# Attention scores from float16 pairs of q and k packed by head, with one TensorE program for all layers

### What does this kernel compute?

```python
x = x + self_attention(layernorm(x))           # rope on q and k, ALiBi bias
x = x + cross_attention(layernorm(x), ctx)     # k and v from ctx, with biases
x = x + msa(layernorm(x) * ln1_w + ln1_b)      # plain self-attention
x = x + moe_mlp(layernorm(x) * ln2_w + ln2_b)  # top-1 of 8 experts, hidden 512
# each attention:
q, k, v = split_heads(seen @ w_q), split_heads(kv_seen @ w_k), split_heads(kv_seen @ w_v)
out = merge_heads(softmax(q @ k.T / sqrt(8)) @ v) @ w_o
```

### What does the change do?

q and k are scaled by 16 (in the weights and biases) and each is written as a sum of two float16 numbers: the large part by ScalarE, the rest by VectorE (`split`). Four transfers a step pack them by head: the 32 rows of a group hold the eight features of one head in four combinations of large and small parts, so that one float16 matmul over 32 rows gives the scores of one head, 64 columns. `partial` thus has 16 matmuls of 64 columns where it had four of 256. The two copies of `apart` hold k and q side by side; the pick matrix of the ALiBi bias is scaled by 256 and the exponential's scale divided by it. The transfer that clears `slots` is issued ahead of those of q and k. In layer 0 the rope writes float32 to `qk32`, from which both parts are taken.

TensorE's program no longer differs by layer (except for the ALiBi bias): the weights of the current layer are copied to `wqkv_now`, the context lies in `seen` beside the transposed rows, and a register selects what is read. TensorE's steps are: 8 written out, a loop of 10, 2 written out, a loop of 28, 6 written out; the other engines keep their loops. Semaphores, order of columns in the weights and a few waits change to fit.

```diff
 SCALE = HD ** -0.5
+QK_SCALE = 16.0
 EXPERTS, HID = 8, 512
...
-        ctxT = sb("ctxT", [P, 2, COLS])
         wqkv = sb("wqkv", [P, LAYERS, 3, DIM])
+        wqkv_now = sb("wqkv_now", [P, 3, DIM])
         wo = sb("wo", [P, LAYERS, DIM])
...
         xn = sb("xn", [P, TPU, DIM])
-        xT = sb("xT", [P, COLS])
+        seen = sb("seen", [P, 3, COLS])
+        seen_flat = seen[:, :, :].rearrange("p a c -> p (a c)")
...
         rope_b = sb("rope_b", [P, 2 * COLS])
-        qkT = sb("qkT", [P, 2, 2, COLS])
-        apart = sb("apart", [P, 2, 2, SLOTS, COLS])
+        qk32 = sb("qk32", [P, 2 * COLS])
+        split = sb("split", [P, 2, 4, COLS], F16)
+        apart = sb("apart", [P, 2, SLOTS, 2, COLS], F16)
...
-        w1_parts = apart[:, :, :, :, :].rearrange("p a i h c -> p (a i h c)").bitcast(F16)
+        w1_parts = whole("w1_parts", [P, 2 * EXPERTS * HID], F16)
         w1_hi, w1_lo = (w1_parts[:, k * EXPERTS * HID:(k + 1) * EXPERTS * HID] for k in range(2))
...
             cv = ins["ctx"].rearrange("p (u c) -> u p c", c=COLS)
-            for u in (0, 1):
-                sp.dma_start(ctxT[:, u, :], cv[u]).then_inc(ctx_in[u], 16)
             cleared = slots.rearrange("(n t p) d -> n p t d", p=P, t=CLEAR)
-            sp.wait_ge(setup_pool, 4)
+            sp.wait_ge(setup_pool, 3)
             def step(N, G, F, C, V, B, O, par):
+                if F is not None and F.least > 1:
+                    sp.wait_ge(p_s, 2 * F.n - 1)
+                if N is not None:
+                    sp.dma_start(cleared[N.n], zero[:, None, :].broadcast_to([P, CLEAR, DIM + 1])).then_inc(zeroed, 16)
                 if F is not None:
                     f = F.n
-                    sp.wait_ge(a_qk if F.layer else d_qk, f + 1 - (UNITS if F.layer else 0))
-                    for s in range(SLOTS):
-                        sp.dma_start(apart[s::SLOTS, par, :, s, :], qkT[s::SLOTS, par, :, :]).then_inc(apart_in[par], 16)
-                if N is not None and N.layer == 1 and N.least > UNITS + 1:
+                    for part, of in enumerate((slice(0, 4, 2), slice(0, 4, 3), slice(1, 3), slice(1, 4, 2))):
+                        if part == 0:
+                            sp.wait_ge(a_qk, f + 1)
+                        elif part == 1:
+                            sp.wait_ge(m1_free if F.layer else d_lo, f + 1)
+                        sp.dma_start(apart[part::4, par, :, :, :], split[:, par, of, :]).then_inc(apart_in[par], 16)
+                if N is not None and N.layer == 1:
                     sp.wait_ge(p_v, N.n - 1)
-                    sp.dma_start(ctxT[:, par, :], cv[N.u]).then_inc(ctx_in[par], 16)
-                if N is not None:
-                    sp.dma_start(cleared[N.n], zero[:, None, :].broadcast_to([P, CLEAR, DIM + 1])).then_inc(zeroed, 16)
+                    sp.dma_start(seen[:, par, :], cv[N.u]).then_inc(ctx_in[par], 16)
...
                     alibi_of_keys()
+                if G is not None and G.layer and isinstance(G.u, int) and G.u == 0:
+                    pool.wait_ge(p_v, G.n)
+                    nc.gpsimd.tensor_copy(wqkv_now[:, :, :], wqkv[:, G.layer, :, :]).then_inc(w_now, 1)
...
                     act.wait_ge(p_pv, 2 * n + t - 1)
-                nc.scalar.activation(probT[:, t, :], kq_ps, ACT.Exp, scale=SCALE).then_inc(a_exp, 1)
+                nc.scalar.activation(probT[:, t, :], kq_ps, ACT.Exp, scale=SCALE / QK_SCALE ** 2).then_inc(a_exp, 1)
...
+            def large_qk(F, par):
+                f = F.n
+                if F.layer:
+                    act.wait_ge(p_qk, f + 1)
+                else:
+                    act.wait_ge(d_qk, f + 1)
+                if F.least > 1:
+                    act.wait_ge(p_s, 2 * f - 3)
+                if F.layer == 1:
+                    for i in range(2):
+                        last = nc.scalar.activation(split[:, par, 2 * i, :], m1[:, i * COLS:(i + 1) * COLS],
+                                                    ACT.Identity, bias=cols[:, i:i + 1])
+                else:
+                    last = nc.scalar.activation(split[:, par, 0::2, :], k_and_q(m1 if F.layer else qk32[:, :]), ACT.Copy)
+                last.then_inc(a_qk, 1)
             def step(N, G, F, C, V, B, O, par):
-                if F is not None and F.layer:
-                    f = F.n
-                    act.wait_ge(p_qk, f + 1)
-                    act.wait_ge(p_s, 2 * f - 1)
-                    if F.layer == 1:
-                        for i in range(2):
-                            last = nc.scalar.activation(qkT[:, par, i, :], m1[:, i * COLS:(i + 1) * COLS],
-                                                        ACT.Identity, bias=cols[:, i:i + 1])
-                    else:
-                        last = nc.scalar.activation(qkT[:, par, :, :].rearrange("p a c -> p (a c)"), m1, ACT.Copy)
-                    last.then_inc(a_qk, 1)
+                if F is not None:
+                    large_qk(F, par)
                 if V is not None:
...
                 if G is not None:
+                    if G.layer == 1:
+                        act.wait_ge(ctx_in[1 - par], 8 * (G.u - (1 - par)) + 16)
+                    if isinstance(G.u, int) and G.u == 0:
+                        act.wait_ge(w_now, G.layer + 1)
                     act.wait_ge(p_xT, G.n + 1)
-                    by_half = xT[:, :].rearrange("p (t b s) -> p b t s", t=TPU, b=2)
+                    by_half = seen[:, 2 if G.layer == 1 else 1 - par, :].rearrange("p (t b s) -> p b t s", t=TPU, b=2)
                     by_tile = m1[:, 0:COLS].rearrange("p (b t s) -> p b t s", t=TPU, b=2)
...
             nc.vector.tensor_scalar(own[:, :], const("pick")[:, 0:SEQ], -1.0, None, ALU.mult)
-            nc.vector.tensor_copy(pick16[:, :], const("pick")).then_inc(setup, 1)
+            nc.vector.tensor_scalar(pick16[:, :], const("pick"), QK_SCALE ** 2, None, ALU.mult).then_inc(setup, 1)
             def late_setup():
                 dve.wait_ge(w_in, 16 * WEIGHTS)
+                nc.vector.tensor_scalar(wqkv[:, :, 0:2, :], wqkv[:, :, 0:2, :], QK_SCALE, None, ALU.mult).then_inc(qk_scaled, 1)
+                dve.wait_ge(qk_scaled, 1)
+                nc.vector.tensor_copy(wqkv_now[:, :, :], wqkv[:, 0, :, :]).then_inc(w_now, 1)
+                nc.vector.tensor_scalar(cols[:, 0:2], cols[:, 0:2], QK_SCALE, None, ALU.mult)
                 exact = probT[:, 0, :].rearrange("p (h s) -> p h s", h=HEADS)
...
+            def small_qk(F, par):
+                dve.wait_ge(a_qk, F.n + 1)
+                if F.layer == 1:
+                    for i in range(2):
+                        last = nc.vector.scalar_tensor_tensor(
+                            out=split[:, par, 2 * i + 1, :], in0=m1[:, i * COLS:(i + 1) * COLS], scalar=cols[:, i:i + 1],
+                            in1=split[:, par, 2 * i, :], op0=ALU.add, op1=ALU.subtract)
+                else:
+                    last = nc.vector.tensor_tensor(split[:, par, 1::2, :], k_and_q(m1 if F.layer else qk32[:, :]),
+                                                   split[:, par, 0::2, :], ALU.subtract)
+                last.then_inc(m1_free if F.layer else d_lo, 1)
             def step(N, G, F, C, V, B, O, par):
...
                     nc.vector.tensor_tensor(blocks(rope_a[:, :]), blocks(m1), tab("cos"), ALU.mult).then_inc(d_rope, 1)
-                    nc.vector.stream_shuffle(rope_b[:, :], m1, [(p + 16) % 32 for p in range(32)]).then_inc(d_rope, 1)
-                    dve.wait_ge(d_rope, 3 * f + 2)
+                    nc.vector.stream_shuffle(rope_b[:, :], m1, [(p + 16) % 32 for p in range(32)]).then_inc(m1_free, 1)
+                    dve.wait_ge(m1_free, f + 1)
                     nc.vector.tensor_tensor(blocks(rope_b[:, :]), blocks(rope_b[:, :]), tab("sin"), ALU.mult).then_inc(d_rope, 1)
...
-                    dve.wait_ge(d_rope, 3 * f + 3)
-                    if F.least > 1:
-                        dve.wait_ge(p_s, 2 * f - 1)
-                    nc.vector.tensor_tensor(qkT[:, par, :, :].rearrange("p a c -> p (a c)"), rope_a[:, :], rope_b[:, :],
-                                            ALU.add).then_inc(d_qk, 1)
+                    dve.wait_ge(d_rope, 2 * f + 2)
+                    if F.least:
+                        dve.wait_ge(d_lo, f)
+                    nc.vector.tensor_tensor(qk32[:, :], rope_a[:, :], rope_b[:, :], ALU.add).then_inc(d_qk, 1)
+                if F is not None and F.layer:
+                    small_qk(F, par)
                 if C is not None:
                     maxima(C, 0)
+                if F is not None and F.layer == 0:
+                    small_qk(F, par)
                 if B is not None:
...
-                for bank in range(2):
-                    g = bank + 2 * later
-                    of = slice(32 * g, 32 * g + 32)
-                    for b in range(2):
-                        last = mm(ps[64 * b:64 * b + 64, bank * 512 + later * 256:bank * 512 + later * 256 + 256],
```

(72 more changed lines are left out.)

### Where does the old version spend its time?

One profiled execution on the slowest core, in us unless ns is written; L12 is line 12 of the kernel. 1 busy time (PEld: TensorE's weight loads), 2 busy tenths in 40 slices (PEclk: granted clock), 3 DMA queues, 4 the chain that ended last, 5 costly groups with the idle time before them and its releaser, 6 DMA issues.

```text
span 623.0 us, 27605 instructions
## 1 busy us (share of the span) xinstructions
PE 514.1 (83%) x11284; PEld 364.6 (59%) x11284; DVE 414.4 (67%) x1144; ACT 270.9 (43%) x482; POOL 185.9 (30%) x273
## 2 busy tenths in 40 slices
PE   2289999999999999999999999999765402999960
PEld 1135566666666766776677777776465401777750
DVE  5556777778756666777766666664667490899963
ACT  1023343443435444555455555555632101677740
POOL 4511112111121222221111111110128783576660
PEclk9999999999999999999999999999965555999995
DMA  9712111011112222222212212111001111222219
GB/s 277 296 35 62 44 51 61 30 59 38 53 49 68 75 81 79 76 76 76 63 52 68 69 53 69 59 59 33 7 2 34 42 34 44 57 74 70 70 52 269
DMA packets 56173, 44.66 MB, mean 72 GB/s; under 512 B 6704, under 2 KB 53552, under 8 KB 55840
## 3 DMA queue, kind: packets, MB, share of 16 engines
q1 hardware_dynamic: 53536, 34.66, 18.6%
q0 software_dynamic: 2272, 4.67, 2.1%
q10 hardware_dynamic: 288, 4.19, 1.6%
HBM read 14.64 MB, written 16.28 MB: 50 GB/s over the span
## 4 chain that ended last, share of the span: by engine, by line
PE 59%; DVE 11%; POOL 9%; issue 7%; DMA 6%; ACT 4%; SPq 3%; POOLq 0%; DVEq 0%; ACTq 0%
PE psum L842 19%; PE psum L905 8%; POOL slots L395 7%; PE psum L891 6%; PE psum L962 6%; PE psum L849 5%; DVE mrow L567 3%; PE psum L970 3%; DMA apart<-qkT 3%; PE psum L954 2%; PE psum L922 2%; PE psum L1061 2%; SPq L303 2%; DVE hs_lo L812 2%; ACT hs L526 2%
## 5 line engine op out<-in xcount | busy, mean ns | idle before, releaser
L567 DVE TENSOR_REDUCE mrow<-psum 128x16 bf16<-128x1024 f32 x96 | 117.5, 1224 | 109.1 <-PE psum L842 108.6
L430 ACT ACTIVATE probT<-psum 128x1024 f32<-128x1024 f32 x96 | 98.3, 1024 | 104.5 <-PE psum L891 104.5
L842 PE MATMUL psum<-apart,qkT 32*64 32x256 f32 x3072 | 135.3, 403 | 6.1 <-ACT probT L430 2.5
L891 PEld LDWEIGHTS psum<-own,mrow 64*64 64x64 bf16 x3072 | 56.0, 107 | 37.3 <-issue 37.3
L364 POOL TENSOR_TENSOR veps<-mom,eps 128x2 f32<-128x2 f32 x48 | 10.0, 208 | 220.7 <-DVE mom L598 220.7
L842 PEld LDWEIGHTS psum<-apart,qkT 32*64 32x64 f32 x3072 | 46.6, 131 | 42.8 <-issue 24.1
L905 PEld LDWEIGHTS psum<-probT,vb 128*18 128x18 f32 x3072 | 45.0, 97 | 38.5 <-issue 36.6
L891 PE MATMUL psum<-own,mrow 64*64 64x64 bf16 x3072 | 66.6, 194 | 0.0
L905 PE MATMUL psum<-probT,vb 128*18 128x64 f32 x3072 | 61.6, 221 | 1.7 <-ACT probT L430 1.7
L377 POOL TENSOR_TENSOR x<-x,rows 128x256 f32<-128x256 f32 (+1 forms) x32 | 24.3, 759 | 101.1 <-DVE xn L637 98.6
L962 PE MATMUL psum<-xT,wqkv 128*128 128x256 f32 x160 | 44.8, 396 | 2.5 <-ACT xT L466 2.5
(11 more groups left out here) (134 smaller groups left out, 968.5 us busy)
## 6 DMA issues: line engine op xcount, KB each, us to landing
apart<-qkT SPq DMA_DIRECT2D x192, 64.0 KB, 1.9
slots<-zero SPq DMA_DIRECT2D x48, 193.5 KB, 3.2
w<-in_w ACTq DMA_DIRECT2D x2, 2048.0 KB, 14.0
xs<-slots SPq DMA_DIRECT2D x39, 64.5 KB
ctxT<-in_ctx SPq DMA_DIRECT2D x16, 128.0 KB, 2.7
y<-results SPq DMA_DIRECT2D x4, 512.0 KB, 6.0
out_x<-y SPq DMA_DIRECT2D x4, 512.0 KB, 5.0
results<-ys,result_row POOLq DMA_INDIRECT x39
```

The lines of the kernel that those rows point to most:

```text
L430: nc.scalar.activation(probT[:, t, :], kq_ps, ACT.Exp, scale=SCALE).then_inc(a_exp, 1)
L567: nc.vector.tensor_reduce(mrow[:, t, :], qk_ps.rearrange("p (h s) -> p h s", h=HEADS), AX.X, ALU.max).then_inc(d_max, 1)
L842: last = mm(ps[64 * b:64 * b + 64, bank * 512 + later * 256:bank * 512 + later * 256 + 256], qkT[of, par, which, tok(t, b)], apart[of, par ...
L891: last = mm(kq_ps[of, h * SEQ:(h + 1) * SEQ], mrow[of, t, h:h + 1].broadcast_to([64, SEQ]), own[of, :], start=False, stop=True, skip_group ...
```

### What were the times without the change?

| what | value |
|---|---|
| time, median of 3 | 624.39 us (624.2 to 628.36) |
| profiled execution, its own time / its span | 624.87 us / 623.0 us |
| busy TensorE (matmul) / VectorE / ScalarE / GpSimd | 514.1 / 414.4 / 270.9 / 185.9 us |
| matmuls of the scores, L842 | 3072 records, 135.3 us busy |
| chain that ended last, TensorE's share | 59% (L842 alone 19%) |

### Did it help?

New time over old: 0.9503, so faster.

The changed kernel takes 595.45 us, median of four runs (593.27 to 596.53), against 626.31 us for the kernel before beside it (624.2 to 628.36): a ratio of 0.9503, 95% interval 0.9451 to 0.9556. The forecast was 599 us. The profiled execution took 596.53 us, its span 594.3 us.

The account below looks back on a forecast made before the run. TensorE was taken to set the pace in attention. From 624.4 us, 22 us (layers 1 and 2) and 6 us (layer 0) come off and 3 us are added: about 599 us, 8 times in 10 between 573 and 630.

Parts of the forecast that it names:

- A group would take 0.31 us if the queue issued so fast: Attention's score groups on TensorE: 0.62 us each would fall to 0.31 us, taken as 0.35 to 0.4 us.
- VectorE, with the small parts of q and k added, would let only 0.7 of 1 us through: Layers 1 and 2: VectorE's added 0.69 us limits the saving to 0.7 us in each of 32 steps, 22 us.
- In layer 0 the exponential would queue behind the large parts: Layer 0, ScalarE: large parts wait for the rope's add, so 0.4 us saved in each of 16 steps, 6 us.
- Scaling and copying weights and register addresses: Added work, with the register addresses in TensorE's program: a cost of some 3 us.
- The stages after attention stay: Everything after the attention stage: no change in time counted.
- Slower, about 635 us: Score matmuls issue no faster than 0.62 us for 32; layer 0 adds 0.5 us to 16 steps; slower: 0.18.

### Why was the prediction right, and where its steps were not?

The forecast, 599 us with a range of 573 to 630, held the measured 595.45 us, and the direction and main cause were right. The main cause: TensorE sets the pace of a step, and a step has four score groups (the matmuls of `partial` for one tile, q by k and k by q) that fell from 0.62 to 0.30 us each when 16 recorded passes over 256 float32 columns became 32 one-pass float16 matmuls of 64 columns. A step of layer 2 fell from 7.82 to 6.57 us, and the 27 units from 16 to 43 took 181.4 us instead of 215.3. That the sum came within 4 us was partly luck: layers 1 and 2 gave more than it counted, layer 0 and the last units less. It also counted no gain from TensorE's new loops, so the same sum stands for the packed scores with the old loops, and that kernel took 631.01 us.

- *A group would take 0.31 us if the queue issued so fast, half of the shift's time since it stands on twice the tiles, and 0.35 to 0.4 us with an allowance.* The allowance was not needed: a group takes 0.30 us, 9.4 ns for each matmul with its weight load. The reason given was not borne out: with the four matmuls of each tile put one behind the other, a group took 0.34 us. Why the shift (the matmuls of `shifted`, which subtract the maxima), also 32 one-pass matmuls of 64 columns but over 64 rows, still takes 0.62 us stays open. The Trainium skill, TensorE: Matmul & The Clock Gate, section "The mechanism", says that matmuls on different tiles overlap, starting some 4 ns apart, and that weight loads are pulled ahead through a window of 64. The trace's 9.4 ns is above that 4 ns; that the order hardly mattered agrees with such a window, but no run isolates it.
- *VectorE, with the small parts of q and k added, would let only 0.7 of 1 us through in each step of layers 1 and 2, 22 us in all.* This step failed. The small parts take 0.69 us as estimated, but VectorE works 5.69 us of a 6.57 us step and TensorE all 6.57; the whole 1.25 us came through, 33.9 us in 27 units.
- *In layer 0 the exponential would queue behind the large parts, so only 0.4 us of each step would be gained, 6 us in all.* For a step of the loop this was right: these fell from 9.8 to about 9.3 us, TensorE waited up to 1.1 us for the exponential, and with the exponential put first they took 8.85 us. But units 0 to 16 took 0.9 us more than before, because steps written out around the loop (10 to 11.7 us each, with stops of up to 2.3 us) gave all of it back.
- *Scaling and copying weights and register addresses would cost some 3 us.* Not seen: unit 0 came 2.9 us earlier, and with the new loops on float32 scores a step stays at 7.82 us, register addresses and all.
- *The stages after attention stay.* They did within 1.5 us; the last units of attention, in written-out steps, lost 5.6 us.
- *Slower, about 635 us, if matmuls issue no faster than the shift's.* This did not happen, but by another way the same packing does end there: with TensorE's old loops put back it took 631.01 us, 1.0% more than before.

What the prediction had not seen at all is the second half of the change. A written-out step runs only as fast as its instructions arrive. Before, a step had 424 matmul and weight-load records in 7.8 us (54 in a microsecond), and no stop showed. Packed, it has 552 in 6.57 us (84 in a microsecond), and where the program runs straight ahead TensorE stops, mostly for 0.5 to 2.4 us, at places where it waits for nothing that the profile shows; most stops are 250 to 256 records apart, or about a multiple of that. In later turns of a loop the stops are gone but for one of 0.18 us, and so are the packets of the queue that carries instructions: nine around the change from layer 0 to layer 1, none from 211 to 387 us. With eight steps written out for each layer this cost the whole gain; with 10 and 28 steps in loops it cost 15 us of such stops. The new loops without the packing gave only 0.3% (623.12 us) and the packing without them lost 1.0%; both together gave 5%. That instructions are the cause, and not the doubled transfers by themselves, is shown by the kernel before with its score matmuls cut in four: the transfers stayed, a loop step had some 808 records in 11.4 us (71 in a microsecond), and the written-out steps took 12 to 18 us, with stops of the same kind. The Trainium skill, Advanced Engine Details and Errata, section "ISA Cache", gives a line of 16 KB, 256 instructions, and 128 KB on TensorE. The trace agrees in the spacing, 252 records between stops, and in the instruction queue's packets, 41 for 0.67 MB. A loop of two packed steps, 1,104 matmul and load records, would be some 70 KB by that page's figure (an estimate) and so would stay in place; that the queue brings nothing in the loops' later turns agrees.

### What carries over to other kernels?

When an engine's stage is made shorter, count what is issued in it: a program written out runs no faster than its instructions arrive, here some 252 records in about 4 to 5.6 us, and stops without a releaser in the middle of a group are its mark. Make the fast steps loops before judging a change that adds instructions, and try the two halves of such a change apart as well as together. In layers 1 and 2 VectorE's added work cost nothing, as it stayed busy for less of a step (5.69 of 6.57 us) than TensorE, which sets the pace. Low busy time alone is no safeguard: in layer 0 ScalarE's added work made TensorE wait up to 1.1 us by its place in the queue.

### What did the runs show of the hardware that was not expected?

- A stop costs more than its idle time. In the windows view of the changed kernel the granted clock was 1.00 in the loops (306.86 to 313.43 us) and a mean of 0.84 in the last written-out steps, so part of those ran at 1.2 GHz; in the kernel before, the steps at that place (424.40 to 440.00 us) had 1.00. With the packed scores and TensorE's old loops, the rest of a shift after a stop of 2.43 us, 31 matmuls, took 1.06 us at a granted clock of 0.50, where all 32 take 0.69 at 1.00. Over attention the mean was 0.95 there (40 to 460 us), 0.97 in the changed kernel (40 to 420 us) and 1.00 in the kernel before (40 to 453 us).

```profile
388.60:409.60 21.00, 14.22 (x543) 11.75 (x542) 7.79 (x13) 8.53 (x15) 0.00 (x0) 0.84 0.18 53
```

- Issuing a transfer has a price of its own: four more transfers of 64 KB in a step, 0.63 us each on the issuing queue, made the kernel before 77 us slower, while twice the bytes in the same four transfers (2.59 us for the four issues, against 2.52) left the changed kernel with 4.3 us of waits for them from 40 to 440 us. The two kernels differ in more than that, so how much of the 77 us the issues themselves cost is not isolated.
